# Rows kept in SBUF from retention through projection to the state-space stage

**Trace summary.** How to read it: one execution, slowest core, us unless ns; L and a number is a source line. 1 busy time by engine, 2 the same in 40 slices (tenths; PEclk the granted TensorE clock), 3 DMA queues, 4 the chain that set the end, 5 groups by cost and what they waited for, 6 DMA issues and landing times. The chain is left out here.

```text
span 3362.9 us, 61306 instructions
## 1 busy us (share of the span) xinstructions
PE 2946.4 (88%) x23697; PEld 2289.1 (68%) x23697; DVE 2183.4 (65%) x4140; ACT 1350.2 (40%) x1952; POOL 742.3 (22%) x673
## 2 busy tenths in 40 slices
PE   5999918929859999999999688599999999699997
PEld 4999907727735555555555377498999999598886
DVE  5444444849958888888888388365565655475554
ACT  0221112123316777777777454122222222164453
POOL 1222243523410000000000167200000000256565
PEclk8999957969969999999999878699999999899998
DMA  4000052446776666666663264312121221234444
GB/s 125 14 25 25 25 168 64 140 140 241 245 161 95 97 97 99 98 99 99 99 98 68 90 200 143 105 63 74 40 76 68 72 76 38 91 103 119 121 125 94
DMA packets 273693, 337.98 MB, mean 101 GB/s; under 512 B 96499, under 2 KB 218137, under 8 KB 273170
## 3 DMA queue, kind: packets, MB, share of 16 engines
q1 hardware_dynamic: 255394, 300.61, 36.1%
q0 software_dynamic: 12288, 26.51, 3.0%
q10 hardware_dynamic: 5760, 7.36, 0.7%
HBM read 205.51 MB, written 134.77 MB: 101 GB/s over the span
## 5 line engine op out<-in xcount | busy, mean ns | idle before, releaser
L1661 ACT ACTIVATE at_prob<-at_ring 128x1024 f32<-128x1024 f32 x576 | 574.1, 1024 | 255.8 <-PE at_ring L1805 208.2
L1710 DVE TENSOR_REDUCE at_top_a<-at_ring 128x2 f32<-128x1024 f32 (+1 forms) x448 | 468.2, 1070 | 129.3 <-PE at_ring L1779 75.1
L1031 ACT ACTIVATE moe_act_raw<-moe_h_bank,moe_b 128x512 f32<-128x512 f32 x256 | 175.9, 689 | 525.2 <-PE moe_h_bank L1156 524.1
L1779 PE MATMUL at_ring<-at_k,at_q 48*128 48x512 f32 (+3 forms) x1536 | 316.9, 424 | 29.7 <-DMA at_k<-scratch_parts 24.5
L1825 PE MATMUL at_pv<-at_prob,at_v_a 128*32 128x512 f32 (+3 forms) x3072 | 308.5, 496 | 1.7 <-ACT at_pv_sb L1668 0.9
L1800 PE MATMUL at_ring<-at_q,at_k 50*128 50x512 f32 (+3 forms) x1536 | 299.6, 410 | 9.6 <-DMA at_q<-at_top_row 9.6
L1173 PE MATMUL moe_o_bank<-moe_w_h,moe_act_h 128*128 128x256 f32 x1024 | 292.4, 286 | 0.0
L1174 PE MATMUL moe_o_bank<-moe_w_l,moe_act_h 128*128 128x256 f32 x1024 | 289.7, 283 | 0.0
L1175 PE MATMUL moe_o_bank<-moe_w_h,moe_act_l 128*128 128x256 f32 x1024 | 289.7, 283 | 0.0
L1800 PEld LDWEIGHTS at_ring<-at_q,at_k 50*128 50x128 f32 x1536 | 146.4, 187 | 141.7 <-ACT at_prob L1661 56.6
L1779 PEld LDWEIGHTS at_ring<-at_k,at_q 48*128 48x128 f32 x1536 | 149.5, 191 | 135.2 <-issue 51.4
(11 more groups left out here) (322 smaller groups left out, 6920.2 us busy)
## 6 DMA issues: line engine op xcount, KB each, us to landing
scratch_parts<-qkv_part SPq DMA_DIRECT2D x128, 256.0 KB, 2.2
at_q<-scratch_parts SPq DMA_DIRECT2D x192, 128.0 KB, 6.6
at_k<-scratch_parts SPq DMA_DIRECT2D x192, 128.0 KB, 7.1
ssm_hankel<-scratch_kpad SPq DMA_DIRECT2D x32, 512.0 KB, 3.4
scratch_expert_in<-at_zeros SPq DMA_DIRECT2D x32, 512.0 KB, 11.4
moe_xin<-scratch_expert_in SPq DMA_DIRECT2D x32, 512.0 KB, 4.0
scratch_expert_out<-moe_res SPq DMA_DIRECT2D x32, 512.0 KB, 2.9
fin_x<-scratch_x SPq DMA_DIRECT2D x32, 512.0 KB, 5.9
```

The costliest lines, as they stand in the source:

```text
L1031: nc.scalar.activation(act_raw[f % 4][:, :], h_bank[f % 4][:, :], ACT.Gelu, bias=b1[:, bass.ds(c, 1)]).then_inc(s_a, 1)
L1661: nc.scalar.activation(prob[(NG * k + g) % 3][n][:, :, :], scores, ACT.Exp).then_inc(s_exp, 1)
L1710: ins = nc.vector.tensor_reduce(to[:, qt % 4, :, a], rows[:, :, c:c + width], AX_X, ALU.max, negate=True)
L1779: ins = nc.tensor.matmul(tile[:, 512 * e + c:512 * e + c + width], q_s[v][r, a, qt * P:qt * P + P], k_s[v][r, a, lo:lo + width], start=Tru ...
```

**Old kernel.**

| what | value |
|---|---|
| median of 3 runs | 3365.53 us (3363.06 to 3365.61) |
| profiled execution | 3364.65 us, span 3362.9 us |
| granted TensorE clock, mean | 0.926 |
| TensorE / VectorE / ScalarE / GpSimd busy | 88% / 65% / 40% / 22% |
| retention's last statistics (VectorE) | begin at 422.35 us |
| state-space stage's first and last DMA issue | 429.12 us, 703.77 us |
| projection's first and last DMA issue | 710.36 us, 951.57 us |
| attention's first DMA issue | 955.57 us |

**Reference program.**

```python
# retention: xn = layernorm(x); x1 = x + silu(xn @ mix[b]) * out
scores = einsum('bid,bjd->bij', q, k) * GAMMA**(i-j) * (i >= j)
out = einsum('bij,bjd->bid', scores, v)
# state-space layer, input u = rmsnorm(layernorm(x1)) * scale1
dA = exp(-exp(A_ssm) * dt); dB = B_ssm * (1 - dA) / exp(A_ssm)
s = s * dA + u_t * dB;  y = sum_n(s * C_ssm);  xa = layernorm(x1) + y + u * D_ssm
# attention's projection, on x1 too
h = layernorm(x1) * ln1_g + ln1_b;  q, k, v = h @ Wqkv;  q, k = rope(q), rope(k)
```

**Change tried.**

- Rows, the identity, and the tiles of attention's first unit are allocated once and live until attention; powers, decays, moments and factors live until the state-space stage. Tiles that are only needed early in retention are slices of the powers' space.
- The order of stages is retention, projection, state-space, attention. Retention keeps its rows chunk-major; no stage reloads x1 or its moments.
- In retention: moments are aggregated a chunk at a time, factors a batch at a time; projection's weights are loaded and split in the first batch; the decays are worked out in the first batch, and their products with the lags in the last one.
- In projection: ScalarE takes the exponentials of the powers and of the lag-weighted decays in the first two groups, and turns each row in place into the state-space input; TensorE makes the taps in the last two groups, with the weights c folded into the small operand (quad_c) instead of into the powers. Values are stored a tile at a time, parts in pieces of 256 floats.
- The decays are broadcast 16 to a feature instead of 32.
- The state-space stage loads attention's first unit, and doesn't wait for its own stores; attention waits for them at its end.
- The barrier with its clearing of semaphores stands once instead of twice.

```diff
-def phase_ssm(nc, ctx, d):
-    u = ctx.enter_context(nc.sbuf_tensor("ssm_u", [P, TILES, D], F32))
+def kept_to_attention(nc, ctx):
+    return {"rows": sb("rows", [P, TILES, D]), "ident": sb("ident", [P, P]),
+            "q0": sb("q0", [P, 2, L], F22), "k0": sb("k0", [P, 2, L], F22), "v_in0": sb("v_in0", [P, CH, 4 * HD])}
...
@@ retention, SyncE
-            sp.wait_ge(c_mom, TILES)
-            sp.dma_start(d["moments1"].rearrange("p (t k) -> p t k", k=2), moments1[:, :, :]).then_inc(s_done, 16)
-            sp.wait_ge(s_done, 16 * (B + 1))
...
@@ retention, GpSimd, each batch at chunk 5
+                    nc.gpsimd.tensor_tensor(factors[:, :, own], terms[:, :, own], minus_half[:, 0:3 * CH].rearrange("p (a b) -> p a b", a=3), ALU.pow).then_inc(s_fac, 1)
...
@@ retention, VectorE
-            for t in range(TILES):
-                if t == 0:
-                    dve.wait_ge(c_stat, TILES)
-                nc.vector.bn_aggr(moments1[:, t, :], stats[:, t, :]).then_inc(c_mom, 1)
+            def x1_moments(b, c):
+                wait_apart(dve, c_stat, b * CH + c + 1, s_passed)
+                nc.vector.bn_aggr(x1_mv[:, c, :], x1_stats[:, c, :]).then_inc(c_mom, 1)
...
+            def taps_first(c):
+                if c == 0:
+                    high_part(nc, w_h, w_raw).then_inc(s_wsplit, 1)
+                elif c == 1:
+                    low_part(nc, w_l, w_raw, w_h).then_inc(s_wsplit, 1)
...
+            def taps_last(c):
...
+                if 2 <= c <= 5:
+                    gs = slice((c - 2) * 16, (c - 1) * 16)
+                    nc.vector.tensor_tensor(powers[:, gs, :], z_t[:, gs].unsqueeze(2).to_broadcast([P, 16, P + 1]),
+                                            lags[:, :].unsqueeze(1).to_broadcast([P, 16, P + 1]), ALU.mult).then_inc(s_td, 1)
...
@@ projection, ScalarE
+                    if not first:
+                        make_u(k - 1, 1 - n, t)
+                    if first:
+                        pw = powers[:, 16 * t:16 * t + 16, :]
+                        nc.scalar.activation(pw, pw, ACT.Exp, scale=-1.0).then_inc(s_exp, 1)
+                    if is_group(k, 1) and t < 2:
+                        act.wait_ge(kept["z_broadcast"], 16)
+                        half = back[:, 0:D * NST // 2] if t == 0 else back[:, D * NST // 2:]
+                        nc.scalar.activation(half, half, ACT.Exp, scale=kept["neg_left"][:, 0:1]).then_inc(s_exp, 1)
...
+            def make_u(k, n, t):
...
+                own = flat[:, bass.ds(((4 * n + t) * B + batch_of(k, n)) * D, D)]
+                nc.scalar.activation(own, own, ACT.Identity, bias=shift[:, bass.ds(4 * k + t, 1)], scale=factors[:, 2, bass.ds(4 * k + t, 1)]).then_inc(s_u, 1)
...
@@ projection, TensorE
+                    if (is_group(k, Q - 2) and t >= 1) or is_group(k, Q - 1):
+                        taps(4 * (k - Q + 2) + t - 1)
+            def taps(i):
...
+                for g in range(G * i // 7, G * (i + 1) // 7):
+                    ins = nc.tensor.matmul(ht_bank[0][:, 4 * g:4 * g + 4], powers[:, g, 1:P + 1], kept["quad_c"][:, g, :], start=False, stop=(g == G - 1))
...
@@ state-space stage
-            for b in range(B):
-                sp.dma_start(u_bc[:, b, :, :], x1_d[:, b * CH:(b + 1) * CH, :]).then_inc(s_x[b], 16)
...
+            load_first_unit(sp, d, kept)
             sp.wait_ge(s_xa, PAIRS)
             for q in range(Q):
                 sp.dma_start(xa_q[q], u_bc[:, q // 2, 4 * (q % 2):4 * (q % 2) + 4, :]).then_inc(s_out, 16)
...
-            sp.wait_ge(s_mo, 16)
...
-                nc.vector.tensor_tensor(powers[:, gs, :], powers[:, gs, :], c_t[:, gs].unsqueeze(2).to_broadcast([P, 16, P + 1]), ALU.mult).then_inc(s_pw, 1)
-            for t in range(TILES):
...
-                nc.vector.tensor_scalar(u[:, slot(t), :], u[:, slot(t), :], mom[:, t, 0:1], rms[:, t:t + 1], ALU.subtract, ALU.mult).then_inc(s_u, 1)
...
@@ build
-    for phases in ((phase_l0, phase_ssm, phase_qkv), (phase_attention, phase_gate, phase_moe), (phase_finish,)):
...
+            for phase in (phase_l0, phase_qkv, phase_ssm):
+                phase(nc, ctx, d, kept)
+        phase_attention(nc, ctx, d, kept)
...
+    nc.all_engine_barrier(sems_to_clear=range(first.num, last.num + 1))
+    with ExitStack() as ctx:
+        for phase in (phase_gate, phase_moe, phase_finish):
+            phase(nc, ctx, d)
```

More of the change, by code:

```diff
@@ L113, in constants, with sb, kept_to_ssm, slot @@
     return c
-def phase_l0(nc, ctx, d):
+def kept_to_attention(nc, ctx):
+    def sb(name, shape, dt=F32):
+        return ctx.enter_context(nc.sbuf_tensor("l_" + name, shape, dt))
+    return {"rows": sb("rows", [P, TILES, D]), "ident": sb("ident", [P, P]),
+            "q0": sb("q0", [P, 2, L], F22), "k0": sb("k0", [P, 2, L], F22), "v_in0": sb("v_in0", [P, CH, 4 * HD])}
+def kept_to_ssm(nc, mid):
+    def sb(name, shape, dt=F32):
+        return mid.enter_context(nc.sbuf_tensor("l_" + name, shape, dt))
+    return {"powers": sb("powers", [P, G, P + 1]), "back": sb("back", [P, D * NST + NST]),
+            "z_t": sb("z_t", [P, G]), "c_t": sb("c_t", [P, G]), "quad_c": sb("quad_c", [P, G, 4]), "w128": sb("w128", [P, G]),
+            "mom": sb("mom", [P, TILES, 2]), "terms": sb("terms", [P, 3, TILES]), "factors": sb("factors", [P, 3, TILES]),
+            "shift": sb("shift", [P, TILES]), "undo": sb("undo", [P, TILES]), "minus_half": sb("minus_half", [P, TILES]),
+            "neg_left": sb("neg_left", [P, 1]), "quad_ones": sb("quad_ones", [P, 4]),
+            "d_row": sb("d_row", [1, G, 4]), "last_row": sb("last_row", [1, P])}
+def slot(t):
+    return t % CH * B + t // CH
+def row_of(rows, b, c):
+    return rows[:, c * B + b, :]
+def phase_l0(nc, ctx, d, kept):
     with ExitStack() as mem:
@@ L126, in phase_l0, with borrow @@
         bank = [mem.enter_context(nc.psum_tensor(f"l0_bank{i}", [P, 512], F32)) for i in range(8)]
-        ident = sb("ident", [P, P])
-        x_all = sb("x_all", [P, TILES, D])
+        ident, x_all = kept["ident"], kept["rows"]
+        powers, back = kept["powers"], kept["back"]
+        mom, terms, factors, minus_half = kept["mom"], kept["terms"], kept["factors"], kept["minus_half"]
+        w_h, w_l = (kept[x][:, :, 0:3 * D] for x in ("q0", "k0"))
+        w_raw = back[:, 0:6 * D].rearrange("p (k n) -> p k n", k=2)
+        lent = powers[:, :, :].rearrange("p g t -> p (g t)")
+        def borrow(k, n, at):
+            return lent[:, at:at + k * n].rearrange("p (k n) -> p k n", k=k)
         stats = sb("stats", [P, TILES, 6])
         moments = sb("moments", [P, TILES, 2])
-        moments1 = sb("moments1", [P, TILES, 2])
         rstd = sb("rstd", [P, TILES])
         var_eps = sb("var_eps", [P, TILES])
-        minus_half = sb("minus_half", [P, TILES])
         decay_mask = sb("decay_mask", [P, P])
@@ L181, in phase_l0 @@
         state = sb("state", [P, 2, 2, D])
+        a_ssm = sb("a_ssm", [P, 2, NST])
+        b_ssm = sb("b_ssm", [P, 2, NST])
+        c_ssm = sb("c_ssm", [P, 2, NST])
+        scale_nat = sb("scale_nat", [P, 2])
+        x1_stats = sb("x1_stats", [P, CH, 6])
+        x1_mv = sb("x1_mv", [P, CH, 2])
+        dt_row = sb("dt_row", [P, NST])
+        exp_a = sb("exp_a", [P, 2, NST])
+        th = sb("th", [P, 2, NST])
+        th1 = sb("th1", [P, 2, NST])
+        z4 = sb("z4", [P, 2, 4, 32])
+        c4 = sb("c4", [P, 2, 4, 32])
+        lags = sb("lags", [P, P + 1])
+        scale_row = sb("scale_row", [1, G, 4])
+        zeros = sb("zeros", [32, 4 * D])
+        z_t, c_t, quad_c, quad_ones, d_row = (kept[x] for x in ("z_t", "c_t", "quad_c", "quad_ones", "d_row"))
         s_const, s_gw, s_qk, s_x = sem("const"), sem("gate_weights"), sem("qk_weights"), [sem(f"x_in{b}") for b in range(B)]
@@ new lines, in _ @@
+            with nc.allow_non_contiguous_dma(reason="256 scales, 256 gains, once"):
+                for dst, src in ((d_row, d["L1_attn_D_ssm"]), (scale_row, d["L1_attn_scale1"])):
+                    sp.dma_start(dst[:, :, :], src.rearrange("(o i g) -> o g i", o=1, i=4)).then_inc(s_par, 16)
+                sp.dma_start(scale_nat[:, :], d["L1_attn_scale1"].rearrange("(k p) -> p k", p=P)).then_inc(s_par, 16)
+            sp.wait_ge(s_pool, 2)
+            sp.dma_start(d["kpad"][:, P:2 * P, :].rearrange("a x c -> a (x c)"), zeros[:, :]).then_inc(kept["kpad_zeroed"], 16)
@@ new lines, in _ @@
+            sp.wait_ge(c_x1, CH)
+            sp.dma_start(x1_d[:, 0], x_bc[:, 0]).then_inc(s_done, 16)
+            sp.wait_ge(s_td, 1)
+            for k in range(2):
+                sp.dma_start(d["z_row"][k * P:(k + 1) * P, :], z4[:, k, 0, 0:NST]).then_inc(s_zz, 16)
+            sp.wait_ge(s_zz, 32)
+            sp.wait_ge(s_wsplit, 2)
+            sp.dma_start(back[:, 0:D * NST], d["z_row"].rearrange("a b -> (a b)").unsqueeze(0).to_broadcast([P, D * NST])).then_inc(s_back, 16)
+            with sp.Fori(1, B) as b:
@@ L237, in _ @@
             nc.gpsimd.memset(minus_half[:, :], -0.5).then_inc(s_pool, 1)
```

(94 more changed lines are left out.)

710 lines of the change are left out of this document (321 added, 389 removed).

**Predicted.** The prediction took chains of small steps between stages, not one engine, to bound the kernel where the change acts. Removing 140 us and giving back 39 us nets 101 us: 3365.5 to 3264 us, 8 chances in 10 for 3238 to 3290 us.

**After the run.** The edit saved 3.6% of the run time.

The changed kernel takes 3243.89 us (median of 4, 3240.98 to 3247.55) where the kernel before took 3364.3 us in the same comparison: ratio 0.9644, interval 0.9627 to 0.966, so 120.4 us less. Forecast were 3264 us.

What follows compares the result with a forecast made beforehand.

Steps and rivals of the forecast that it cites:

- 128 us from the chains: Between retention, projection and state-space stage: 103 us before the local states and 50 us around projection's start leave, 25 us remain.
- 12 us at attention's start: At attention's start: first unit's loads are done ahead and row stores no longer awaited, saving about 12 us.
- the cost in retention: Retention's last batch: VectorE writes powers, 9.0 us mostly exposed; with weight split, small steps and factors, some 5 us more: +13.
- exponentials in projection's first groups: Projection's first two groups: exponentials on ScalarE delay them, +5 us; VectorE still holds a group at 12.7 us.
- the taps at projection's end: Projection's last two groups: the 27.5 us of tap matmuls stand where TensorE has little room, +18 us.
- the stores beside attention's start: At attention's start: row stores run beside the first attention loads, +3 us.
- The strongest way to the other side: Projection's loop: half-length parts and ScalarE's state-space input raise groups from 12.7 to 20 us, giving back 117 us: about 3381 us.

**Why the prediction was right, and where its terms were off.**

The cause of the gain is that the chains between stages left the path. Where the kernel before spent 153.3 us between the end of retention and the local states and again between the state-space stage and the values of projection's first group, the changed kernel spends 27.4 us, 125.9 us less. The state-space stage's end to attention's first matmul gave 12.5 us more, and 18.7 us came back elsewhere, which leaves the 119.8 us between the two profiled spans.

**Right: what was removed.** The forecast took 128 us from the chains and 12 us at attention's start, 140 us; measured were 125.9 + 12.5 = 138.4 us. The runs say which parts of it count. With the whole tap chain (parameters, decays, powers, exponentials, taps) put back ahead of the local states the kernel took 3280.1 us, 36 us more. With the powers to minus one half of all 192 columns taken at projection's start it took 3277.5 us, 34 us more; VectorE waited 31.2 us for one GpSimd instruction, and 29 us of that show on the path. The kernel before had three such waits for GpSimd on its path, 10.7 us each. With rows and moments loaded again for projection it took 3251.5 us, 8 us more, with groups of 12.7 us as before. What the change is named for, rows staying in SBUF, is the smallest of the three; the state-space stage's own load of the rows was not put back, and in the kernel before it was hidden, as VectorE used the rows from 496 to 518 us beside tap matmuls that ran until 525 us. All late together, with attention's first unit too, took 3329.7 us (ratio 0.9893 to the kernel before, interval 0.9877 to 0.991): about 86 of the 120 us are named by undoing them. The multiplication of the powers by c, put back into the late tap chain, cost 9 us more (ratio 0.9775 against 0.9748 to the kernel before); the narrower broadcast of the decays is 9 us by the traces, not run; some 17 us stay unassigned.

**Wrong in size: the cost in retention, forecast as 13 us, was at most 1.6 us.** The failing step was that most of the 9.0 us in which VectorE writes the powers would be exposed. Retention's chunks were 5.45 us long with VectorE waiting 2.0 us for TensorE before the gate product (L432) and 0.7 us before the next decayed queries (L402), as VectorE's timeline of the kernel before shows:

```profile
402.59 0.42 DVE L432 TENSOR_TENSOR l_sg<-l_bank,l_gate 128x256 f32<-128x256 f32 x1 [2.00 <-PE l_bank L548]
403.70 0.42 DVE L402 TENSOR_TENSOR l_q_d<-l_bank,l_decay_row 128x256 f32<-128x256 f32 x1 [0.69 <-PE l_bank L504]
```

The four products of powers, 10.3 us in all, ran in those waits. VectorE's timeline of the changed kernel, around the second product:

```profile
403.23 0.42 DVE L605 TENSOR_TENSOR l_sg<-l_bank,l_gate 128x256 f32<-128x256 f32 x1 [0.32 <-PE l_bank L735]
...
403.79 2.84 DVE L575 TENSOR_TENSOR l_powers<-l_z_t,l_lags 128x2064 f32<-128x2064 f32 x1
...
408.82 0.42 DVE L605 TENSOR_TENSOR l_sg<-l_bank,l_gate 128x256 f32<-128x256 f32 x1 [0.32 <-PE l_bank L735]
```

The wait for TensorE ahead of the gate product is 0.3 us instead of 2.0 us, and the chunk is 5.6 us instead of 5.45 us. Retention's last statistics began at 423.99 us instead of 422.35 us; with the same retention, the kernel that loads rows again began them at 422.22 us, so that even the 1.6 us may be no more than the spread between executions. The slack of an engine in a loop is what an added instruction meets first; the forecast charged it nearly in full though each chunk's waits were in view.

**Wrong in size: exponentials in projection's first groups, forecast as 5 us, cost nothing that shows.** From the first group's values to those of the fourteenth were 168.5 us before and 166.9 us after. The kernel with the tap chain late, which has no such exponentials in projection, gives the direct comparison: from retention's last statistics to the fourteenth group's values 193.0 us (422.16 to 615.14 us), against 193.1 us with them (423.99 to 617.09 us). The first group got 1.6 us longer (26.2 us against 24.6 us), and that was won back in the groups behind it.

**Near: the taps at projection's end, forecast as 18 us, cost 13 us.** From the fourteenth group's last values to the last parts were 29.3 us before and 42.5 us after. The reason given was that TensorE has little room there, and that is right: their own 14.8 us (7 blocks of 2.07 to 2.29 us) are nearly all of it. What the forecast did not see is that these same 128 matmuls take 27.5 us at the half clock, 1.2 GHz, when they stand in one piece, as they did in the kernel before. Put behind projection's last group, they took 27.5 us again and the kernel 3260.2 us, 13 us more by the ratios to the kernel before. So they cost about 13 us between other matmuls and about 26 us in one piece behind them.

**Near: the stores beside attention's start, forecast as 3 us.** Attention's first matmul to the end took 4.0 us longer. In the first unit TensorE's wait for a row that goes through DMA (at_top_row) grew from 9.6 to 12.6 us. With the stores awaited and the first unit loaded after them, in the kernel with everything late, it was 10.2 us; in the five other kernels that keep this part of the change it was 11.8 to 12.3 us. So this wait does hang on the transfers beside it, whether on the stores or on the next unit's loads is not shown, and of the rest of the 4.0 us no run shows the cause. The state-space stage, for which the forecast had no term, took 1.5 us longer: its 512 matmuls of the local states took 29.3 us instead of 27.8 us, at a granted clock of 0.93 instead of 0.95. The barrier removed between the experts and the last stage gave 0.3 us (49.4 us against 49.0 us from the third but last store to that stage's first load).

Together 18.7 us came back where 39 us were forecast, and that is the 20 us between 3264 us and the measured 3243.9 us. The strongest way to the other side, parts in shorter pieces and ScalarE's extra work making a group longer, did not occur: a group stayed at 12.7 us.

**What to carry to other kernels.**

Between two stages look for the chain of small steps and for single slow instructions, and move them under an earlier loop whose engines wait: here 10.3 us of VectorE products and seven GpSimd instructions of 4.2 us cost retention at most 1.6 us, while not loading the data again for projection was worth 8 us alone. When the big loads are gone, look at the small ones: in the changed kernel ScalarE waits at projection's start until 432.0 us, 8 us after retention's last statistics, for a load of 256 values issued at 427.7 us, which could be issued during retention; that was not run. Count what each loop's waits can swallow before charging added work to the path. Many narrow matmuls in one piece can run at half clock though TensorE looks fully busy: here spreading them among wide ones made the kernel 13 us faster than the one piece behind the loop. Read the granted clock of both placements.

**What the runs showed of the hardware.**

**A busy TensorE at half clock.** The 128 tap matmuls with 4 columns ran back to back for 27.2 us with TensorE busy for all of it, at a granted clock of 0.50 (1.2 GHz). In the placement behind projection the clock had fallen to 0.50 with the last transposes, after short waits of 1.65 and 0.97 us; it didn't rise during the taps. It was higher again in the 512 matmuls of 64 columns that follow: 0.96 over 23 us of them in the kernel with the tap chain late. The Trainium skill, "TensorE: Matmul & The Clock Gate", section "What's actually happening", says that the clock is throttled by default and that activity releases it, set by how busy TensorE has been recently. For the idle stretches the trace agrees (0.50 from 461 to 497 us in the kernel before, with TensorE busy for 1.6 of the 36 us); for a stretch that the profile shows as fully busy it does not, and there the measurement decides: a full row of busy time is no proof of the full clock.

A shorter stretch like it, whose cause is not shown: behind the first block of 18 taps in the changed kernel, wide matmuls ran at half clock for a moment, the 512-column ones taking 0.63 us instead of 0.40 us. The window with the clock:

```profile
623.90:627.30 3.40, 3.40 (x12) 2.83 (x12) 1.38 (x3) 0.00 (x0) 0.00 (x0) 0.51 0.44 155
```

Behind the next five blocks there was none (1.00 from 628 to 653 us). Behind the seventh the clock fell with projection's last transposes (0.50 from 655.0 to 657.2 us), as it did without any block between the groups.

**A VectorE product and a GpSimd add excluded each other.** GpSimd's timeline of the changed kernel in retention's last batch:

```profile
403.74 0.73 POOL L343 TENSOR_TENSOR l_rows<-l_rows,l_sg 128x256 f32<-128x256 f32 x1 [2.22 <-DVE l_sg L605]
405.77 1.34 POOL L333 TENSOR_TENSOR l_xn_d<-l_xn,l_decay_col 128x256 f32<-128x256 f32 x1 [1.30 <-PE l_bank L722]
409.32 2.88 POOL L343 TENSOR_TENSOR l_rows<-l_rows,l_sg 128x256 f32<-128x256 f32 x1 [2.22 <-DVE l_sg L605]
```

The add at 409.32 us, 0.01 us behind a VectorE product of 2.30 us, took 2.88 us instead of 0.73 us; the add at 403.74 us, 0.05 us ahead of a product, took its 0.73 us and the product 2.84 us. The same holds for the multiplication by decays at 405.77 us, which took 1.34 us instead of 0.61 us beside a product that ended at 406.63 us. In these rows whichever started second waited the other out. The Trainium skill, "SBUF — State Buffer", section "SBUF: two separate sides", says that the shared pair of ports is a lock held for a whole instruction, also against a VectorE instruction with two SBUF inputs if the GpSimd one reads SBUF; these rows agree.

**GpSimd's power.** Taking a power cost 10.6 us for 64 columns and 4.17 us for 24, about 0.17 us a column, so three such instructions of 64 columns on the path of the kernel before were 32 us. An add of 256 columns took 0.73 us there.
